# Two-layer transformer: up chunks in four PSUM banks, first maximum ahead of the last value copies, adaLN products spread over the start

**Profile.** How to read it: one execution, slowest core, us unless ns; L and a number is a source line. 1 busy time by engine, 2 the same in 40 slices (tenths; PEclk the granted TensorE clock), 3 DMA queues, 4 the chain that set the end, 5 groups by cost and what they waited for, 6 DMA issues and landing times.

```text
span 880.4 us, 19921 instructions
## 1 busy us (share of the span) xinstructions
PE 851.1 (97%) x7572; PEld 738.3 (84%) x7572; DVE 615.1 (70%) x1606; ACT 551.8 (63%) x1025; POOL 373.8 (42%) x404
## 2 busy tenths in 40 slices
PE   7989999999999999999999999999999999999988
PEld 6767988979898897978878788897988879798877
DVE  6866786868778687776958668577675857767550
ACT  4538467493856749376593856848476584847733
POOL 4605537182452817348073451615235061433424
PEclk9989999999999999999999999999999999999999
DMA  9410040300303021031200301010010101000000
GB/s 312 107 36 14 2 133 1 94 4 1 97 2 97 2 61 37 2 96 40 85 1 1 99 2 51 2 52 2 1 52 2 52 1 27 26 1 25 1 25 25
DMA packets 32974, 36.86 MB, mean 42 GB/s; under 512 B 2224, under 2 KB 30640, under 8 KB 32880
## 3 DMA queue, kind: packets, MB, share of 16 engines
q1 hardware_dynamic: 32880, 35.60, 13.9%
HBM read 27.08 MB, written 8.52 MB: 40 GB/s over the span
## 4 chain that ended last, share of the span: by engine, by line
PE 79%; ACT 13%; issue 5%; DVE 3%; DMA 0%; POOL 0%; POOLq 0%; SPq 0%; DVEq 0%; ACTq 0%
PE bank_l L483 20%; PE bank_l L351 11%; PE bank_t L351 8%; PE bank_o L448 6%; PE bank_o L437 6%; PE bank_s L351 5%; PE bank_t L421 5%; ACT probs L926 4%; ACT hid_full L947 4%; PE bank_s L408 3%; PE bank_l L465 3%; PE bank_o L351 3%; ACT L947 2%; PE bank_o L442 2%; PE bank_l L337 2%
## 5 line engine op out<-in xcount | busy, mean ns | idle before, releaser
L1110 POOL TENSOR_TENSOR hid_lo<-hid_full,hid_hi 128x512 fp32r<-128x512 f32 x128 | 162.9, 1299 | 55.5 <-ACT hid_hi L959 55.1
L483 PE MATMUL bank_l<-w_hi,hid_hi 128*128 128x256 f32 x480 | 146.5, 305 | 0.0
L483 PE MATMUL bank_l<-w_hi,hid_lo 128*128 128x256 f32 x480 | 134.0, 279 | 0.0
L483 PE MATMUL bank_l<-w_lo,hid_hi 128*128 128x256 f32 x480 | 133.8, 279 | 0.0
L724 DVE TENSOR_REDUCE row_max<-bank_s 128x8 f32<-128x512 f32 x128 | 87.8, 686 | 52.9 <-PE bank_s L408 52.4
L931 ACT ACTIVATE probsT<-bank_t 128x512 f32<-128x512 f32 x128 | 69.1, 591 | 67.0 <-PE bank_t L421 67.0
L1073 POOL TENSOR_TENSOR rstd_m<-ve_m,half_neg 128x3 f32<-128x3 f32 (+1 forms) x32 | 23.3, 727 | 182.4 <-DVE ve_m L627 182.4
L483 PEld LDWEIGHTS bank_l<-w_hi,hid_hi 128*128 128x128 f32 x480 | 91.0, 189 | 3.1
L351 PE MATMUL bank_l<-xm_hi,w_hi 128*128 128x512 f32 x192 | 83.1, 433 | 9.1 <-ACT hid_full L947 9.1
L727 DVE TENSOR_TENSOR probs<-bank_s,row_max 128x512 f32<-128x512 f32 x128 | 88.5, 691 | 4.4
L483 PEld LDWEIGHTS bank_l<-w_lo,hid_hi 128*128 128x128 f32 x480 | 90.5, 188 | 0.0
(11 more groups left out here) (146 smaller groups left out, 1997.3 us busy)
## 6 DMA issues: line engine op xcount, KB each, us to landing
x_in<-in_x SPq DMA_DIRECT2D x8, 512.0 KB, 6.5
gate_a<-gate_table SPq DMA_DIRECT2D x16, 256.0 KB, 4.3
gate_m<-gate_table SPq DMA_DIRECT2D x16, 256.0 KB, 5.1
between_layers<-x_attn SPq DMA_DIRECT2D x8, 512.0 KB, 5.8
x_in<-between_layers SPq DMA_DIRECT2D x8, 512.0 KB, 4.9
out<-x_attn SPq DMA_DIRECT2D x7, 512.0 KB, 3.3
stage<-in_w SPq DMA_DIRECT2D x2, 1024.0 KB, 10.7
early<-in_wada SPq DMA_DIRECT2D x1, 1024.0 KB, 8.1
```

The costliest lines, as they stand in the source:

```text
L483: mm = pe.matmul(bank[:, 0:D], hid[x][:, c, t * P:(t + 1) * P], w2[w][:, c, :], start=(c == x == w == 0), stop=(c == MC - 1 and x == 1))
L1110: pool.tensor_tensor(hid[1][:, c, :], hid_full[:, c % 4, :], hid[0][:, c, :].bitcast(F32), ALU.subtract).then_inc(hid_lo_done, 1)
```

**Starting point.**

| what | value |
|---|---|
| median of three runs | 882.59 us |
| the profiled execution, its span | 882.15 us, 880.4 us |
| mean granted clock of TensorE | 0.994 of full speed |
| busy: TensorE, weight loads, VectorE, ScalarE, GpSimd | 97%, 84%, 70%, 63%, 42% |
| chain that ended last: TensorE, ScalarE, issue, VectorE | 79%, 13%, 5%, 3% |
| a gelu (L947), a rounding to hid_hi (L959), a rest hid_lo (L1110) | 686, 630, 1299 ns |
| a maximum (L724), a subtraction (L727), an exp (L926) | 686, 691, 626 ns |
| table loads of ScalarE in a steady block | 4, of 1.28 us |
| chain in step 2: scores 0 begins, second pair of probs transposes ends | 123.26 us, 143.64 us |
| that chain's pieces: scores, first two up chunks, two up chunks | 1.21, 2.54, 3.07 us |
| a pair of probs transposes, of pv, of attention transposes, a projection | 0.87, 1.06, 0.22, 0.86 us |
| VectorE's four value copies of a bank (L713) | 1.27 us |

**Reference program.**

```python
mod = silu(condition) @ Wada + bada               # layer 0: six vectors of 256 for each sequence
sh_a, sc_a, gt_a, sh_m, sc_m, gt_m = split(mod, 6)
xm = layernorm(x, g1, be1) * (1 + sc_a) + sh_a
x = x + gt_a * attention(xm, Wqkv, Wproj, bproj)  # 16 heads of 16, causal softmax
xm = layernorm(x, g2, be2) * (1 + sc_m) + sh_m
x = x + gt_m * (gelu(xm @ W1 + b1) @ W2 + b2)     # hidden 1024, exact gelu
# layer 1: scale, shift = split(cond @ W.T + b) for each norm; no gates; same attention and MLP
```

**Patch.** The up chunks get four banks: chunks 2 and 3 go to bank_o, whose last readers they wait for, and pv of the same step waits for gelu 2 and 3. On ScalarE both first exps go ahead of the first gelu, and exps 2 and 3 behind the last one; the table load by hand is gone from these steps. On VectorE the first two shifts go ahead of value copies 2 and 3. On TensorE down of tile 0 goes ahead of the second probs transposes. At the start, 6 filler products go, the products for the MLP modulation and the gates go ahead of the queries, and the products of layer 1's tables are split over the stages of step 0. In step 0 modulate goes behind the last divides. The preparation of layer 1's weights moves by a few places.

```diff
--- before.py
+++ after.py
@@ -212,6 +212,10 @@
 
         def proj_read(n, tiles):
             return (proj_gated if n < NB else attn_out, NT * n + tiles)
+
+        def up_bank(c):
+
+            return bank_o[c - 2] if c in (2, 3) else bank_l[c % 2]
 
         def down_read(m, tiles):
             return (down_gated if m < NB else mlp_out, NT * m + tiles)
@@ -426,6 +430,8 @@
                     pe.wait_ge(gates_ready, 2)
                 wait(pe, probsT_ready, BS * n + s // 2 * 2 + 2)
                 wait(pe, attnT_ready, BS * n + s - 1)
+                if s < 2 and n > 0:
+                    wait(pe, gelu_done, MC * (n - 1) + 3 + s)
                 if s % 2 == 0:
 
                     if s >= 2:
@@ -449,8 +455,16 @@
                 mm.then_inc(proj_done, 1)
 
             def up(m, l, c):
-                wait(pe, gelu_done, MC * m + c - 1)
-                split_products(bank_l[c % 2][:, :], lambda k, w, x: w1[w][:, k, c * P:(c + 1) * P], lambda k, w, x: xm[x][:, k, :]).then_inc(up_done, 1)
+                if c == 2:
+                    wait(pe, *proj_read(m, NT))
+                elif c == 3 and m < 2 * NB - 1:
+                    wait(pe, v_act, 8 * (m + 1) + 4)
+                    wait(pe, v_dve, 8 * (m + 1) + 4)
+                elif c == 3:
+                    wait(pe, attnT_ready, BS * (m + 1))
+                else:
+                    wait(pe, gelu_done, MC * m + {4: 1, 5: 2, 6: 5, 7: 6}[c])
+                split_products(up_bank(c)[:, :], lambda k, w, x: w1[w][:, k, c * P:(c + 1) * P], lambda k, w, x: xm[x][:, k, :]).then_inc(up_done, 1)
 
             def up_first_two(m, l):
 
@@ -475,6 +489,8 @@
                 bank = (bank_s if alone else bank_l)[t % 2]
                 if first == 0 and t >= 2:
                     wait(pe, *down_read(m, t - 1))
+                elif first == 0 and not alone:
+                    wait(pe, gelu_done, MC * m + 7 + t)
                 for c in range(first, end):
                     if t == 0:
                         wait(pe, hid_lo_done, MC * m + c + 1)
@@ -508,9 +524,16 @@
                         mm = pe.matmul(bank_o[0][0:NSEQ, g * D:(g + 1) * D], siluT[:, k, :], wada[:, k, at * D:(at + 1) * D], start=(k == 0), stop=(k == KT - 1))
                 mm.then_inc(gates_done, 1)
 
-            def mods_l1_and_fold():
+            def mods_l1(i, w):
                 pe.wait_ge(wad1_loaded, 32)
-                mods(bank_l[1], [w[:, :, h * D:(h + 1) * D] for w in (wad1, wad2) for h in range(2)], condT)
+                for h in range(2):
+                    for j in range(KT):
+                        for k in range(KT):
+                            o0 = ((2 * i + h) * KT + j) * NSEQ
+                            mm = pe.matmul(bank_l[1][:, o0:o0 + NSEQ], w[:, k, h * D + j * P:h * D + (j + 1) * P], condT[:, k, :], start=(k == 0), stop=(k == KT - 1))
+                mm.then_inc(mods_done, 1)
+
+            def fold():
                 first_use(wproj_loaded[1])
                 pe.wait_ge(tables_ready, 2)
                 for k in range(KT):
@@ -525,7 +548,8 @@
             mods(bank_l[0], [wada[:, :, at * D:(at + 1) * D] for at in (1, 0)], siluT)
             pe.wait_ge(ident_loaded, 16)
             transposes_a(0)
-            keep_busy(bank_l[1], cond, 10)
+            keep_busy(bank_l[1], cond, 4)
+            mods_m0_and_gates()
 
             def step(st):
                 if st.mlp and st.mlp[0] == 0:
@@ -534,7 +558,6 @@
                     n, l, b = st.attn
                     qkv(n, l, st.mlp)
                     if n == 0:
-                        mods_m0_and_gates()
                         pe.wait_ge(zeroed, 3)
                 if st.mlp:
                     m, lm, bm = st.mlp
@@ -550,41 +573,53 @@
                     return
                 scores(n, l, b, 0)
                 if n == 0:
-                    mods_l1_and_fold()
+                    mods_l1(0, wad1)
                 if st.mlp:
                     up_first_two(m, lm)
                     for c in range(2, MC // 2):
                         up(m, lm, c)
-                for g in range(1, BS // 2):
-                    if g == 1:
-                        scores(n, l, b, 1)
-                        if st.mlp:
-                            up(m, lm, 4)
-                    for s in (2 * g - 2, 2 * g - 1):
-                        probs_transposes(n, s)
-                    if st.mlp and g == 1:
-                        up(m, lm, 5)
-                    elif st.mlp:
-                        down(m, lm, 0 if g == 2 else 2, 0, MC if g == 2 else 4)
-                    for s in (2 * g - 2, 2 * g - 1):
-                        pv(n, s)
-                    if g < 3:
-                        scores(n, l, b, g + 1)
-                    if st.mlp and g == 1:
-                        up(m, lm, 6)
-                    elif st.mlp and g == 2:
-                        down(m, lm, 1, 0, 4)
-                    elif st.mlp:
-                        down(m, lm, 2, 4, 6)
-                    for s in (2 * g - 2, 2 * g - 1):
-                        attn_transpose(n, s)
-                    if st.mlp and g == 1:
-                        up(m, lm, 7)
-                    elif st.mlp and g == 2:
-                        down(m, lm, 1, 4, MC)
-                    elif st.mlp:
-                        down(m, lm, 2, 6, MC)
-                    project(n, l, g - 1)
+                scores(n, l, b, 1)
+
+                def both(what, g):
+                    for s in (2 * g, 2 * g + 1):
+                        what(n, s)
+
+                both(probs_transposes, 0)
+                if n == 0:
+                    mods_l1(1, wad2)
+                if st.mlp:
+                    up(m, lm, 4)
+                    up(m, lm, 5)
+                both(pv, 0)
+                scores(n, l, b, 2)
+                both(attn_transpose, 0)
+                if st.mlp:
+                    up(m, lm, 6)
+                    up(m, lm, 7)
+                project(n, l, 0)
+                if st.mlp:
+                    down(m, lm, 0)
+                both(probs_transposes, 1)
+                if n == 0:
+                    fold()
+                if st.mlp:
+                    down(m, lm, 1, 0, 4)
+                both(pv, 1)
+                scores(n, l, b, 3)
+                both(attn_transpose, 1)
+                if st.mlp:
+                    down(m, lm, 1, 4, MC)
+                project(n, l, 1)
+                both(probs_transposes, 2)
+                if st.mlp:
+                    down(m, lm, 2, 0, 4)
+                both(pv, 2)
+                if st.mlp:
+                    down(m, lm, 2, 4, 6)
+                both(attn_transpose, 2)
+                if st.mlp:
+                    down(m, lm, 2, 6, MC)
+                project(n, l, 2)
                 for s in (6, 7):
                     probs_transposes(n, s)
                 if st.nxt:
@@ -789,17 +824,14 @@
                     i = dve.scalar_tensor_tensor(out=mod_add[:, 0, norm, k, :], in0=sh_ps, scalar=col(sh, k), in1=table_tmp[:, k, :], op0=ALU.add, op1=ALU.add)
                 i.then_inc(tables_ready, 1)
 
-            def table_m0_and_gates():
-                dve.wait_ge(mods_done, 2)
-                dve.wait_ge(tables_ready, 1)
-                table_l0(1, "g2", "be2", "bada_sh_m")
+            def gate_table():
                 dve.wait_ge(gates_done, 1)
                 dve.wait_ge(bada_loaded, 16)
                 for g in range(2):
                     dve.tensor_tensor(gates[:, g, :], bank_o[0][0:NSEQ, g * D:(g + 1) * D], bada_gates[:, g, :], ALU.add).then_inc(gates_ready, 1)
 
             def tables_l1_and_fold():
-                dve.wait_ge(mods_done, 3)
+                dve.wait_ge(mods_done, 4)
                 for norm, sh in enumerate(("sh1_1", "sh2_1")):
                     for k in range(KT):
                         sc_ps = bank_l[1][:, (2 * norm * KT + k) * NSEQ:(2 * norm * KT + k + 1) * NSEQ]
@@ -818,9 +850,12 @@
             dve.wait_ge(tables_ready, 1)
             modulate_a(0, 0, 0, soon=True)
             rest(0, hi_done_a, lo_done_a)
+            gate_table()
             stats_a(1)
             wait(dve, xnT_done_a, KT)
             normalise_a(1)
+            dve.wait_ge(mods_done, 2)
+            table_l0(1, "g2", "be2", "bada_sh_m")
             dve.wait_ge(zeroed, 3)
 
             def step(st):
@@ -842,19 +877,19 @@
                     dve.wait_ge(tables_ready, 4)
                 if st.mlp:
                     modulate(m, lm, bm, 1, bank_l, xnT_done_m, mod_mul_m, mod_add_m, (lo_done_a, KT * (n + 1)))
-                for t in range(NT):
-                    if st.mlp and t == 2:
-                        rest(m, hi_done_m, lo_done_m)
-                    values(n, t)
-                if n == 0:
-                    table_m0_and_gates()
+                values(n, 0)
+                values(n, 1)
+                if st.mlp:
+                    rest(m, hi_done_m, lo_done_m)
                 shift(n, 0)
```

(81 more changed lines are left out.)

**Outcome.** The edit saved 1.1% of the run time.

| kernel | median us | runs | ratio to before, 95% interval |
|---|---|---|---|
| before | 882.47 | 4 | 1 |
| after | 873.22 (871.95 to 874.22) | 4 | 0.9892 [0.9871, 0.9914] |

The change makes the kernel 1.1% faster; 861 us were forecast, with a range up to 873. The profiled execution took 874.22 us, its span is 872.1 us against 880.4.

The account below looks back on a forecast made before the run. TensorE was taken to bound the kernel, busy for 97% of the span. The terms summed as 882.6 - 19 (blocks) - 4 (start) = 859.6, said as 861 us with small layer-change losses; range 851 to 873 us in 8 of 10 cases.

Parts of the forecast that it names:

- 1.3 us for each of 15 blocks: Stretch of up chunks: 1.9 us idle less 0.6 us of new waiting leaves 1.3 us a block, 19 us in all.
- 1.9 us of idle time: From scores 0 to the second pair of probs transposes, 20.4 us hold 18.5 us of TensorE's work; 1.9 us stand idle.
- 0.6 us of new waiting: Given back per block: exps 2 and 3 behind gelu 7 and a table load, first down product earlier against GpSimd's rests.
- 18.5 us of TensorE's own work: Sum of TensorE's work claimed for the 20.4 us from scores 0 to the end of the second probs transposes.
- the chain leave TensorE for gelu 2: In one block's up chunks, the chain leaves TensorE for gelu 0, gelu 2, and a table load with gelu 4 behind it.
- the first maxima start 2.5 us earlier: On VectorE, two value copies of 1.27 us go behind the first maxima, which start about 2.5 us earlier.
- 4 us in the start: First block: 3.8 us of products move into filler or waiting time and the attn_n wait shrinks; counted as 4 us saved.
- the wait of 1.86 us: First block: TensorE's wait for attn_n, claimed to shrink from 1.86 us as divide goes ahead of modulate.
- the later start of the queries: At the start: some of the first block's saving was said to return as later queries; no separate size given.
- 1.4 us for losses where the layers change: At the layer change: small losses, taken by rounding the sum of 859.6 us to 861 us.
- The strongest way to the other side: Exps 2 and 3 3 us late, TensorE losing 1.1 us more in 15 blocks, start's 4 us lost: 895 us; slower 0.05.

**Why the prediction was right on the direction and wrong on the size.**

**The gain is real and comes from the stretch of up chunks.** The change measured 873.2 us against 882.5 us (ratio 0.9892, interval 0.9871 to 0.9914); 861 us were forecast. TensorE's weight loads stood 18.9 us for gelu results before and 1.3 us after. The main cause has two parts. With the four banks alone the kernel took 876.28 us (ratio 0.9922, interval 0.9908 to 0.9937), 0.4 us less in each steady block, because gelu 3 no longer stands for an up chunk that had to wait for a bank. The rest of a steady block's gain came with the new orders on top of them: a layer 1 block takes 50.80 us with the whole change, 51.60 us with the banks alone, 52.00 us before. With the orders both exps stand ahead of the first gelu, and 32 table loads of 1.28 us are left of 62. The orders without the banks weren't run, so their shares can't be told apart further. The Trainium skill's rule on the page "ScalarE: Activation LUTs", section "Table sets: the hidden batching unit", to batch activations by table set bears on this: the trace agrees in so far as a layer 1 block with two table loads fewer is 0.8 us shorter, but no run takes the loads apart from the rest of the new orders.

**1.3 us for each of 15 blocks: close in layer 1, half in layer 0.** Blocks of layer 1 gained 1.20 us, those of layer 0 0.68 us. The step that failed took the idle time of the stretch up to the second probs transposes as the gain of the whole block. The new order also moves 1.42 us of down products from behind scores 3 to ahead of pv, and there they had covered VectorE's shifts, additions and statistics before the third pair of divides. In layer 0 these are longer by the gate products (0.41 us each), and its addition of down takes 0.89 us instead of 0.42 us beside GpSimd's residuals, which the change also made later. TensorE's weight loads wait 0.6 to 0.8 us a block for attn_n, 0.2 us before. With 0.7 us of the products put back the kernel took 868.29 us (ratio 0.9827, interval 0.981 to 0.9843) and a layer 0 block 50.91 us, a gain of 1.08 us on before. Moving VectorE's statistics behind the divides instead gave 875.85 us: the wait came back one pair later, behind modulate.

**That 1.3 us came close in layer 1 is partly luck.** It was 1.9 us of idle time less 0.6 us of new waiting, and neither is in the traces. The idle time rests on 18.5 us of TensorE's own work in a stretch of 20.4 us, from scores 0 to the second probs transposes. The pieces in the table of the profile before add up to 19.3 us (3 x 1.21, 2.54, 3 x 3.07, 2 x 0.87, 1.06, 0.22, 0.86), and after the change the same work ran without a wait in 22.05 - 2.83 = 19.2 us. So 1.2 us were idle, all of it was won, and no new waiting shows there. Two more readings were off without effect on the time. The forecast had the chain leave TensorE for gelu 2; the gelu at 130.88 us of step 2, which waited for up chunk 3, is gelu 3. And it had the first maxima start 2.5 us earlier; 1.27 us is the time of all four copies of a bank, and the first maximum came 1.2 us earlier (10.65 us behind the first query read of block 4 instead of 11.85 us).

**4 us in the start: the kernel lost 3.4 us in the traces instead (45.44 to 46.17 us for step 0, 17.45 to 20.13 us ahead of it).** The step that failed counted moved products as saved and did not ask what stood behind the moved VectorE work. Layer 1's tables went from a place ahead of the maximum of scores 1, which VectorE reached 0.17 us too early all the same, to a place ahead of the second projection's gate product, for which pv of sequences 4 and 5 waits: 2.3 us, where it waited 0.74 us before. And divide went ahead of modulate on VectorE, but ScalarE still read attnT behind its rounding of modulate's output: the wait of 1.86 us that the forecast wanted to shrink was replaced by one of 3.06 us. The granted clock fell to the lower level after each, and a projection took 2.07 us instead of 1.13 us; before, only the last projection of step 0 was so slow. With the tables one stage later and attnT read first the kernel took 866.95 us (ratio 0.9813, interval 0.9794 to 0.9832), step 0 40.04 us. With the whole old start in place it took 870.84 us. So the new start, products and divide together, is worth 4 us against the old one (870.84 - 866.95) once the two waits are cut. This is the size that was forecast; what the products and the divide give one by one was not run. Part of the 3.4 us is chance: among the traces whose first 16 products took 3.6 us, the first read falls at 18.55 and 18.77 us with the old start and at 20.03 to 20.13 us with the new one, so the later start of the queries costs 1.3 to 1.6 us and not 2.7 us.

**The layer change: a term that was sized far too small.** The forecast took 1.4 us for losses where the layers change. Steps 7 and 8 took 54.62 and 55.05 us, 1.9 us more than before together, where 2.6 us less were counted, so the term had to be 4.5 us. In step 7 TensorE waits 1.8 us for attn_n, with slow products behind (granted clock 0.55 to 0.59 from 418 to 422 us; the next projection takes 1.30 us of the chain instead of 0.86 us). GpSimd's rests of the new weights, 2 x 2.0 us, run beside VectorE's addition of the projection (1.62 us instead of 0.42 us). Before, they ran beside its addition of down (1.45 us), and TensorE's weight loads waited 0.2 us for attn_n. With the rests moved behind rstd the kernel took 873.12 us: they met the next operations. With the 0.7 us of down products put back step 7 is 2.7 us shorter. In that run the rests also miss these additions (0.71 and 0.51 us), and the granted clock stays at 1.00, so the share of the missing cover and that of the meeting are not told apart in step 7. In step 8 VectorE's xn, beside GpSimd's rests, sets when TensorE goes on: it comes only 0.46 us sooner in the step, TensorE's weight loads wait 2.9 us instead of 2.2 us, and then the granted clock reads 0.56 and 0.59 from 476 to 480 us, where it stays at 1.00 before. From the end of the wait to the next step's first read of queries 9.20 us pass instead of 8.06 us. No run took this wait away, so it is not shown that the slow products come from it.

**The sum.** Start 7.4 us worse than counted, steps 1 to 6 3.4 us, steps 7 and 8 4.5 us, less the 1.4 us allowed for small losses: 13.9 us, against 13.3 us between the forecast of -21.6 us and the spans' -8.3 us (15 x 1.3 was rounded down by 0.5). Steps 9 to the end came in at 9.2 us where 9.1 us were counted. The kernel with step 0's two waits cut and the one with down products put back were not run as one.

**The strongest way to the other side did not come.** It was that exps 2 and 3 come 3 us late behind the gelus and cost TensorE 1.1 us more in every block. Exps 2 and 3 do stand behind gelu 7 and a table load, but the second probs transposes begin at 146.87 us of step 2, right behind the down product, and no wait for exps shows. The 895 us forecast for this case does not follow from its terms: 15 x 1.1 us on top of 882.6 us with the start's 4 us lost is 899 us; 895 us has the 4 us won.

**What to carry to other kernels.**

When filler work on the bounding engine moves to fill one wait, look at what it covered where it stood: half of the moved products put back, 0.7 us in each block, was worth 5 us here. When an operation goes ahead of another on one engine, follow its result through the next engine's fixed order, or the wait only changes its name. Work moved out of one stage saves nothing until its consumer's place on the other engine has been checked against the release that TensorE waits for there.

**What the runs showed of the hardware.**

- The start differs between executions with the same first instructions: the 16 products of the first modulation took 1.97 us in some traces and 3.65 us in others (the granted clock of the profile reads 1.00 at the slow ones too), and the first query read of the new start fell between 18.00 and 20.13 us. A difference of 2 us in the start can't be read from one trace.
- GpSimd's 128x768 subtraction slows VectorE's additions of two SBUF operands from 0.42 us to 1.45 us (before the change), 1.62 us (after it) and 1.97 us (with the rests later), and four normalisations with one SBUF tensor and column operands from 1.38 us to 2.86 us.
- A change of table costs 1.28 us: in the kernel after, the rounding ahead of it ends at 144.57 us of step 2, the load begins at 144.59 us and exp at 145.89 us. The Trainium skill, page "ScalarE: Activation LUTs", section "What ACT_TABLE_LOAD costs", has about 1283 ns for the load, which the trace agrees with, and about 1380 ns of drain besides, which no gap of this trace shows; the measurement decides.
